# Attention over graph edges: one mirrored block in four transposed by VectorE and moved by DMA

## What was changed

Of the mirrored pairs from pair 8 to the end of the fifth group, about every fourth is "moved", 13 in all: 8, 12, 16, 21, 25, 29, 33, 37, 41, 45, 49, 53 and 57. For these VectorE transposes 32 x 32 blocks of the words into `packed32`, 16 SyncE transfers of 32 partitions x 1 KB each carry the blocks to their partitions in `slot`, and VectorE multiplies them by the edges from there; the product with the table stands four or five pairs later, in place of the next moved pair's own one (`HOST`, `GUEST`). All the mirrored edge tiles are now loaded by GpSimd's converting DMA straight into `adj_t`, three pairs ahead; `stage`, SyncE's loads and both conversions are gone. The scratch for GpSimd's descriptors grows from 2048 to 8192.

```diff
+    MOVED, HOST = moved_pairs(PAIR)
+    NORMAL = [k for k in FAR if k not in MOVED]
+    N_BEFORE = [sum(m < k for m in NORMAL) for k in range(NP + 1)]
+    M_BEFORE = [sum(m < k for m in MOVED) for k in range(NP + 1)]
+    GUEST = {HOST[k]: k for k in MOVED}
+    FAR_AT = [GUEST.get(k, k if k in NORMAL else None) for k in range(NP)]
+    ORDER = [k for k in FAR_AT if k is not None]
...
-        stage = sb("stage", [P, 2 * TILE], fp32)
         word = sb("word", [P, 2 * TILE], fp32)
         near = sb("near", [P, 2 * TILE], fp32)
         far = sb("far", [P, 2 * TILE], fp32)
+        packed32 = sb("packed32", [P, TILE], fp32)
+        slot = sb("moved_words", [P, TILE], fp32)
...
-            def load_far(k):
-
-                m = FAR_BEFORE[k]
-                sp.dma_start(stage[:, m % 2 * TILE:(m % 2 + 1) * TILE], adj_in[k + m + 1]).then_inc(s_far_in[m % 2], 16)
-
-            load_far(FAR[0])
-            load_far(FAR[1])
+            def move_blocks(k):
+
+                i = M_BEFORE[k]
+                sp.wait_ge(s_blocks, i + 1)
+                if i >= 1:
+                    sp.wait_ge(s_far_m, i)
+                for a in range(4):
+                    for q in range(4):
+                        sp.dma_start(slot[32 * a:32 * a + 32, 256 * q:256 * q + 256], packed32[32 * q:32 * q + 32, 256 * a:256 * a + 256]
+                                     ).then_inc(s_moved, 16)
+
             sp.dma_start(w_in[:, 0:D], w_neigh_in).then_inc(s_w, 16)
             sp.dma_start(w_in[:, D:2 * D], w_self_in).then_inc(s_w, 16)
             for k in range(2, NP):
-                m = FAR_BEFORE[k]
-                if PAIR[k][2] and m >= 2:
-                    sp.wait_ge(far_sem(m), m // 2)
-                    load_far(k)
+                if k in MOVED:
+                    move_blocks(k)
...
-            def convert_far(k):
+            def load_far(k):
 
                 m = FAR_BEFORE[k]
-                pool.wait_ge(s_far_in[0], (m // 2 + 1) * 16)
                 if m == FAR_BEFORE[FIRST[2]]:
 
                     pool.wait_ge(s_tab, NS - 1)
                     pool.wait_ge(s_tab_first, 1)
                     pool.wait_ge(s_mean, 1)
                     pool.wait_ge(s_wsplit, 1)
-                pool.tensor_scalar(far_adj(k, adj_tb), stage[:, 0:TILE].rearrange("p (t c) -> p t c", t=TPS),
-                                   FP8_ONE, 0.0, ALU.mult, ALU.add).then_inc(s_adjt_p, 1)
+                pool.dma_start(far_adj(k, adj_t), adj_in[k + m + 1].rearrange("p (t c) -> p t c", t=TPS)
+                               ).then_inc(s_far_in[m % 4], 16)
...
                 if k + LEAD < NP:
                     load_near(k + LEAD)
-                if k + 2 < NP and PAIR[k + 2][2] and FAR_BEFORE[k + 2] % 2 == 0:
-                    convert_far(k + 2)
+                    if PAIR[k + LEAD][2]:
+                        load_far(k + LEAD)
...
-            def convert(k):
-
-                m = FAR_BEFORE[k]
-                act.wait_ge(s_far_in[1], (m // 2 + 1) * 16)
-                if m == FAR_BEFORE[FIRST[2]] + 1:
-
-                    act.wait_ge(s_tab, NS - 1)
-                    act.wait_ge(s_tab_first, 1)
-                    act.wait_ge(s_mean, 1)
-                    act.wait_ge(s_wsplit, 1)
-                act.activation(far_adj(k, adj_tb), stage[:, TILE:2 * TILE].rearrange("p (t c) -> p t c", t=TPS),
-                               ACT.Copy, scale=float(FP8_ONE)).then_inc(s_adjt_a, 1)
...
+                    if k - 2 in MOVED:
+                        act.wait_ge(s_blocks, M_BEFORE[k - 1])
+                    elif PAIR[k - 2][2]:
+                        act.wait_ge(s_turn, N_BEFORE[k - 1])
...
-                    if k + 1 < NP and PAIR[k + 1][2] and FAR_BEFORE[k + 1] % 2 == 1:
-                        convert(k + 1)
...
+                m, n = FAR_BEFORE[k], N_BEFORE[k]
+                dve.wait_ge(s_turn, n + 1)
+                dve.wait_ge(s_far_in[m % 4], 16 * (m // 4 + 1))
+                at = ORDER.index(k)
+                if at >= 2:
+                    dve.wait_ge(s_pvt, at - 1)
                 dve.tensor_tensor(
-                    ring(far, m).rearrange("p (c t n) -> p c t n", c=2, t=TPS),
+                    ring(far, at).rearrange("p (c t n) -> p c t n", c=2, t=TPS),
                     ps[:, TURN:TURN + 2, :].rearrange("p c (t n) -> p c t n", t=TPS),
                     far_adj(k, adj_t).rearrange("p t (c n) -> p c t n", c=2), ALU.mult).then_inc(s_far, 1)
 
+            def transpose_blocks(k):
+
+                dve.wait_ge(s_elo, 2 * k + 2)
+                if M_BEFORE[k] >= 1:
+                    dve.wait_ge(s_moved, 256 * M_BEFORE[k])
+                dve.transpose(packed32[:, :].rearrange("p (a ct r) -> p a ct r", a=4, r=32),
+                              ring(word, k).rearrange("p (ct a r) -> p a ct r", a=4, r=32)).then_inc(s_blocks, 1)
+
+            def mask_moved(k):
+
+                m, i = FAR_BEFORE[k], M_BEFORE[k]
+                dve.wait_ge(s_moved, 256 * (i + 1))
+                dve.wait_ge(s_far_in[m % 4], 16 * (m // 4 + 1))
+                at = ORDER.index(k)
+                if at >= 2:
+                    dve.wait_ge(s_pvt, at - 1)
+                dve.tensor_tensor(
+                    ring(far, at).rearrange("p (c t q r) -> p c t q r", c=2, t=TPS, q=4),
+                    slot[:, :].rearrange("p (q c t r) -> p c t q r", q=4, c=2, t=TPS),
+                    far_adj(k, adj_t).rearrange("p t (c q r) -> p c t q r", c=2, q=4), ALU.mult).then_inc(s_far_m, 1)
...
+                    if FAR_AT[k] is not None:
+                        spill(FAR_AT[k])
+                    if k + 1 in NORMAL:
                         mask_far(k + 1)
+                    if k + 1 in GUEST:
+                        mask_moved(GUEST[k + 1])
+                    if k + 1 in MOVED:
+                        transpose_blocks(k + 1)
...
+                at, n = ORDER.index(k), N_BEFORE[k]
+                if k in MOVED:
+                    pe.wait_ge(s_far_m, M_BEFORE[k] + 1)
+                else:
+                    pe.wait_ge(s_far, n + 1)
+                if at >= 1:
+                    pe.wait_ge(s_spill, at)
...
-                if PAIR[k][2]:
-                    attend_far(k)
-                    if k % 2 == 0 and 3 <= k // 2 + 2 < NS:
-                        unit_transpose(k // 2 + 2)
+                if FAR_AT[k] is not None:
+                    attend_far(FAR_AT[k])
                 else:
                     attend_near(k)
-                if k + 1 < NP and PAIR[k + 1][2]:
+                if k % 2 == 0 and 3 <= k // 2 + 2 < NS:
+                    unit_transpose(k // 2 + 2)
+                if k + 1 in NORMAL:
                     turns(k + 1)
-                if PAIR[k][2]:
+                if FAR_AT[k] is not None:
                     attend_near(k)
...
+def moved_pairs(order):
+    far = [both for _, _, both in order]
+    moved, host = [], {}
+    k = 8
+    while k < len(order) and order[k][0] < 5:
+        if not far[k]:
+            k += 1
+            continue
+        at = k + 4
+        moved.append(k)
+        if order[at][0] >= 5:
+            at = min(i for i in range(at, len(order)) if not far[i])
+        host[k] = at
+        k = at
+    return moved, host
...
-    nc = _bacc.Bacc("TRN2", target_bir_lowering=False, num_devices=1, dynamic_dma_scratch_size=2048)
+    nc = _bacc.Bacc("TRN2", target_bir_lowering=False, num_devices=1, dynamic_dma_scratch_size=8192)
```

More of the change, by code:

```diff
@@ L253, in gnn_program @@
         HIGH, LOW = 1, 0
-        def far_sem(m):
-            return s_adjt_a if m % 2 else s_adjt_p
         s_x = [sem(f"x_loaded{i}") for i in range(XP)]
@@ L262, in gnn_program @@
         s_near_in = [sem(f"near_tile_loaded{i}") for i in range(4)]
-        s_far_in = [sem(f"far_tile_loaded{i}") for i in range(2)]
+        s_far_in = [sem(f"far_tile_loaded{i}") for i in range(4)]
         s_xr = sem("x_loaded_again")
@@ L288, in gnn_program @@
         s_tab = sem("table_ready")
-        s_adjt_p = sem("far_adj_by_gpsimd")
-        s_adjt_a = sem("far_adj_by_scalar")
         s_scores = sem("score_chunk_ready")
@@ L296, in gnn_program @@
         s_far = sem("far_words_masked")
+        s_blocks = sem("blocks_transposed_by_vector")
+        s_moved = sem("blocks_moved")
+        s_far_m = sem("moved_words_masked")
         s_pvd = sem("near_pair_attended")
@@ L455, in _ @@
                                ).then_inc(s_flag, 1)
+            load_far(FAR[0])
             inverse_norms(2, 3)
@@ L557, in exps @@
                     act.wait_ge(s_near, k - 1)
-                    if PAIR[k - 2][2]:
-                        act.wait_ge(s_turn, FAR_BEFORE[k - 1])
+                    if k - 2 in MOVED:
+                        act.wait_ge(s_blocks, M_BEFORE[k - 1])
+                    elif PAIR[k - 2][2]:
+                        act.wait_ge(s_turn, N_BEFORE[k - 1])
                 if general:
@@ L748, in new_rows @@
                 if s >= 1:
```

(39 more changed lines are left out.)

## The program it belongs to

```python
h = relu(layernorm(x))
cos = beta[0] * (h @ h.T) / (norm2 @ norm2.T + 1e-07)   # norm2: row norms of h
P = softmax(cos + (1.0 - adj) * -1e9, axis=1)
x = x + P @ h
h = relu(layernorm(x))
deg = clip(sum(adj, axis=1), 1.0)
out = x + h @ W_self + (adj @ h / deg) @ W_neigh
```

## Baseline

| | before |
|---|---|
| median of 3 runs | 492.41 us |
| the profiled execution's own time | 492.51 us |
| span of its trace | 490.7 us |
| TensorE busy | 466.7 us, 95% |
| VectorE busy | 276.6 us, 56% |
| ScalarE busy | 288.5 us, 59% |
| GpSimd busy | 255.8 us, 52% |
| granted TensorE clock | 0.999 of full speed |
| TensorE in the chain that ended last | 86% |
| DMA share and TensorE busy, 210 to 260 us | 0.65 and 49.95 of 50 us |

### Its profile

How to read it: one execution, slowest core, us unless ns; L and a number is a source line. 1 busy time by engine, 2 the same in 40 slices (tenths; PEclk the granted TensorE clock), 3 DMA queues, 4 the chain that set the end, 5 groups by cost and what they waited for, 6 DMA issues and landing times.

```text
span 490.7 us, 12317 instructions
## 1 busy us (share of the span) xinstructions
PE 466.7 (95%) x5200; PEld 390.5 (80%) x5200; DVE 276.6 (56%) x672; ACT 288.5 (59%) x437; POOL 255.8 (52%) x249
## 2 busy tenths in 40 slices
PE   0879999999999999999999999998998999999997
PEld 1747888888788887888878887886787888888886
DVE  6966656667565685656856675775766410122232
ACT  2999788776977768976598669777864000000000
POOL 3889777666866658765587478666662000000000
PEclk9999999999999999999999999999999999999999
DMA  8167865765787555976569647846500000000000
GB/s 248 23 74 157 160 144 114 121 150 75 135 167 144 118 80 106 185 153 116 72 126 173 117 65 137 164 68 97 74 7 1 17 7 23 23 23 23 24 23 21
DMA packets 31547, 46.05 MB, mean 94 GB/s; under 512 B 2560, under 2 KB 24320, under 8 KB 31488
## 3 DMA queue, kind: packets, MB, share of 16 engines
q0 software_dynamic: 10368, 9.44, 25.5%
q1 hardware_dynamic: 21120, 35.79, 23.2%
HBM read 71.43 MB, written 2.10 MB: 150 GB/s over the span
## 4 chain that ended last, share of the span: by engine, by line
PE 86%; DVE 5%; ACT 4%; POOL 2%; issue 1%; DMA 1%; SPq 0%; DVEq 0%; POOLq 0%; ACTq 0%
PE ps L1114 22%; PE ps L991 17%; PE ps L1002 10%; PE ps L1097 6%; PE ps L1094 6%; PE ps L1096 6%; PE ps L1069 5%; PE ps L1072 5%; PE ps L1071 5%; ACT word L566 1%; ACT ps L567 1%; DVE adj_t L655 1%; DMA x_sb<-in_x_dram 1%; POOL adj_t L398 1%; PE ps L1026 1%
## 5 line engine op out<-in xcount | busy, mean ns | idle before, releaser
L421 POOL TENSOR_TENSOR near<-word,adj_t 128x1024 f32<-128x1024 f32 x72 | 144.9, 2013 | 101.7 <-DVE word L800 98.2
L566 ACT ACTIVATE word<-ps,small 128x512 f16<-128x512 f32 x144 | 136.1, 945 | 74.3 <-PE ps L991 74.2
L800 DVE TENSOR_TENSOR word<-ps,word 128x512 f16<-128x512 f32 x144 | 106.0, 736 | 95.7 <-ACT ps L567 95.6
L1114 PE MATMUL ps<-table,adj_t 128*128 128x257 f16 x1024 | 114.7, 274 | 0.0
L991 PE MATMUL ps<-unit_t 128*128 128x512 f16 x432 | 107.2, 379 | 3.8 <-DVE word L800 2.0
L1114 PEld LDWEIGHTS ps<-table,adj_t 128*128 128x128 fp8e4 x1024 | 100.0, 98 | 13.5
L567 ACT ACTIVATE ps<-ps,small 128x512 f32<-128x512 f32 x144 | 108.0, 750 | 0.0
L1094 PE MATMUL ps<-table,near 128*128 128x129 f16 x576 | 102.6, 219 | 1.6 <-POOL near L421 1.5
L1097 PE MATMUL ps<-table,near 128*128 128x129 f16 x576 | 102.9, 222 | 0.0
L1096 PE MATMUL ps<-table,near 128*128 128x128 f16 x576 | 102.6, 219 | 0.0
L1069 PE MATMUL ps<-table,far 128*128 128x129 f16 x448 | 79.9, 219 | 0.5 <-DVE far L810 0.3
(11 more groups left out here) (86 smaller groups left out, 440.8 us busy)
## 6 DMA issues: line engine op xcount, KB each, us to landing
stage<-in_adj_dram SPq DMA_DIRECT2D x56, 512.0 KB, 4.6
adj_t<-in_adj_dram POOLq DMA_DIRECT2D x72, 128.0 KB, 4.0
x_sb<-in_x_dram SPq DMA_DIRECT2D x4, 512.0 KB, 6.3
x_again<-in_x_dram SPq DMA_DIRECT2D x7, 256.0 KB, 5.6
out_dram<-x_sb SPq DMA_DIRECT2D x7, 256.0 KB, 2.8
far<-in_x_dram SPq DMA_DIRECT2D x1, 256.0 KB, 5.0
out_dram<-x_sb SPq DMA_DIRECT2D x1, 192.0 KB, 2.0
adj_t<-in_L_gnn_W_neigh_dram SPq DMA_DIRECT2D x1, 64.0 KB, 5.7
```

Of the source, the lines that this page charges most:

```text
L421: pool.tensor_tensor(ring(near, k), ring(word, k), adj_t[:, near_adj(k)], ALU.mult).then_inc(s_near, 1)
L566: act.activation(half(word16, k, c, 0, HIGH, TPS), score(k, c), ACT.Exp, bias=exp_bias, scale=exp_scale)
L800: dve.tensor_tensor(half(word16, k, c, 0, LOW, TPS), score(k, c), half(word16, k, c, 0, HIGH, TPS), ALU.subtract).then_inc(s_elo, 1)
L1114: return pe.matmul(ps[:, agg_bank(g, t), 0:TW], adj_t[:, at:at + P], tab(b), start=(b == 0), stop=(b == T - 1))
```

## Forecast, written ahead of the run

The prediction took TensorE to bound the kernel: 492.4 us less 13 x 0.88 = 11.4 us gives 481.0, plus 1 us for stalls gives 482.0 us, range 479.5 to 495.

## Measured

The edit hardly moved the run time (-0.31%).

The changed kernel took 490.91 us (median of 20 runs, 489.57 to 493.18) against 492.38 us (20 runs, 492.23 to 492.87): ratio 0.9969, interval 0.9961 to 0.9977. It is faster by 1.5 us where 10.4 were forecast.

The account below looks back on a forecast made before the run.

Parts of the forecast that it names:

- TensorE bounds the stretch, and 13 x 0.88 = 11.4 us of its work go.: TensorE: eight fp32 transposes, 0.88 us per mirrored pair, vanish for 13 of 56 pairs, all on the path: 11.4 us.
- VectorE has about 4.3 us of work against a TensorE iteration of 4.05 us, and should catch up in the three that follow.: VectorE, iteration where mask and block transpose meet: 4.3 us against 4.05, lag made up in the next three iterations.
- The masks of the moved pairs only change their source.: VectorE's masks for the 13 moved pairs: only where they read from changes.
- The allowance of 1 us for stalls: Whole kernel: 1 us added to the 481.0 us left after removing the transposes.
- GpSimd's issue of a mirrored edge load, 1.0 to 1.5 us each: GpSimd: 56 issues of 512 pieces at 1.0 to 1.5 us; GpSimd then works 3.6 to 4.1 of each 4.7 us.
- the rival at 2.4 us and 501 us: GpSimd: issue time scales with pieces, 2.4 us each, 5.1 us a pair against 4.93, ending near 501; slower overall 0.29.
- Transfers of 4.0 to 4.5 us of 4.7: DMA engines: edge loads, mirrored loads with smaller pieces, and the moves together take 4.0 to 4.5 of each 4.7 us.
- The direction: Whole kernel: faster 0.64, same 0.07, slower 0.29.

Follow-up runs that it names:

- the kernel with the other order at pair 8: Changed kernel with attend_near(8) put behind turns(9) instead of ahead of it in TensorE's program, only in pair 8's iteration: 489.93 us, ratio 0.9955.

## Looking back

### Why the prediction was wrong

**TensorE bounds the stretch, and 13 x 0.88 = 11.4 us of its work go.** Right as to the time: of the 13 intervals between two pairs' scores that lost their transposes, 11 are 0.87 to 0.88 us shorter than with the edge loads of the change alone. TensorE's busy time fell by 9.9 us and not by 11.4; the ends of its matmuls are modelled, and where the difference lies was not isolated. With the work of VectorE's block transposes cut to a sixth as well, the kernel took 483.8 us, 8.6 below before.

**"VectorE has about 4.3 us of work against a TensorE iteration of 4.05 us, and should catch up in the three that follow."** This is the step that failed, and the main cause of the outcome: the 13 block transposes on VectorE cost 7.1 us of a gross gain of 11.4, for with their work alone cut from 1.24 to 0.21 us each the time fell from 490.9 to 483.8 us. The durations were right: one iteration, the work on one pair, asks VectorE for two low parts (each makes the low half of a score chunk's words and so frees its bank; 0.73 us each), the addition to x_sb (0.41), the mask of a moved pair (1.22) and the block transpose (1.24, where 1.22 was estimated), 4.3 us. The conclusion was not right everywhere. To catch up later VectorE must be allowed to lag, and the buffers between the engines allow little lag: three PSUM banks for the scores, two word buffers, two masked buffers. From the scores of one pair to those of the next, TensorE mostly took no longer with the full transposes than with the short ones, so VectorE did catch up there. But in four such intervals it took 1.02 to 1.05 us longer, the whole difference between the two transposes: TensorE waited for VectorE within the next pair's scores or right behind them. In three of the four, a tile of the second layer had just used one of the three score banks, so that TensorE's next score chunk needed the bank of the very low part that stood behind mask and transpose; its waits there were 1.4, 1.4 and 1.6 us.

A removed wait does not help by itself. With the transpose ahead of the mask, ScalarE's wait for it fell from 19.9 to 1.1 us and the kernel took 492.9 us; with the second low part ahead of both it took 496.6. Both orders keep the work behind the first low part, for which VectorE idles up to 2.0 us. In eight of 13 cases the block transpose had its inputs and its buffer at least 1.2 us before that low part began. Whether it would be nearly free there is open, as no run has it there.

**The masks of the moved pairs only change their source.** Eleven of 13 took 1.2 us like the others. Two took 2.31 and 1.43 us, beside a mask of GpSimd (last section); what they cost was not isolated.

**The allowance of 1 us for stalls** is the term of the sum that was mis-sized: 491.6 us with the edge loads alone, less 11.4, is 480.2; measured 490.9, so stalls of 10.7 us. The block transposes' work accounts for 7.1 of them, and the order in the iteration of the first moved pair for about 1.0. Without the transfers between partitions the kernel was 0.4 us faster, although each block transpose then had to wait for the mask ahead of it, 1.8 us in all by the profiles, so they may account for about 2 (an estimate from these two figures). Together that is nearly all of the 10.7 us, if the shares add up; no run took two of the causes away together.

**GpSimd's issue of a mirrored edge load, 1.0 to 1.5 us each; the rival at 2.4 us and 501 us.** Both too high: 0.75 us for 512 pieces against 0.60 us for 128. With the edge loads of the change alone the kernel took 491.6 us, 0.7 us less than before; the gain lies ahead of the scores of pair 8, and its cause is open. The rival, an issue that takes four times as long for four times the pieces, never came into play (its own terms, 56 x 0.17 us on top of 492.4, give 501.9).

**Transfers of 4.0 to 4.5 us of 4.7.** Right, at the low end: a mirrored edge load cost the 16 engines (0.488 x 488.2 - 0.255 x 490.7) / 56 = 2.0 us, and their share was 0.83 to 0.90 from 60 to 310 us, 3.9 to 4.2 us of 4.7. The share as such cost nothing that shows: with short block transposes the share reached 0.93, and TensorE was busy for 49.5 of 50 us in that stretch.

**The direction** was right, and 490.9 us lies within the range of 479.5 to 495, but that is luck: the range reached up to 495 with GpSimd's issue time as the risk named for a slower kernel, and the loss came from VectorE.

### What to carry to other kernels

Work moved from the bounding engine to one with a low busy share is free only if it fits into the gaps of the iteration in which it falls. Add up that iteration and count the buffers that let the engine lag. Look for iterations in which other work takes a turn in the same buffers: here three such iterations and one with a group's last rows to write paid for the transpose in full, and most paid next to nothing. The average (56% busy before) says nothing on that. When reordering only moves the wait from one engine to another, a run with the new work cut to almost nothing shows what it costs where it stands; then look for idle time in which its inputs are ready.

### What the runs showed of the hardware

```profile
125.21 2.31 DVE L826 TENSOR_TENSOR far<-moved_words,adj_t 128x1024 f32<-128x1024 f32 x1
...
299.23 1.43 DVE L826 TENSOR_TENSOR far<-moved_words,adj_t 128x1024 f32<-128x1024 f32 x1
```
```profile
124.43 2.01 POOL L428 TENSOR_TENSOR near<-word,adj_t 128x1024 f32<-128x1024 f32 x1
...
297.53 2.03 POOL L428 TENSOR_TENSOR near<-word,adj_t 128x1024 f32<-128x1024 f32 x1
```

They ended 1.08 and 1.10 us after GpSimd's, nearly as if they had begun there; the median length is 1.215 us. With the low part ahead of VectorE's mask it was the other way round: GpSimd's masks, released by that low part just as VectorE's began, grew to 2.5 to 3.0 us in nine of 72 and to 152.1 us in all from 145.1. The Trainium skill, "SBUF — State Buffer", section "Who interferes with whom", says that a VectorE instruction with two SBUF inputs contends with a GpSimd one that reads SBUF, and that the later one waits; the trace agrees with both. The mask from PSUM (L805), with one SBUF input, stayed at 1.22 us.

**Sixteen transfers took 10.4 us to issue.** The chain of waits of the changed kernel, 189 to 206 us, shows SyncE's queue spend 0.59 us on each transfer of 32 KB, and the timeline has all 16 of a pair:

```profile
189.84 10.35 SPq L355 DMA_DIRECT2D moved_words<-packed  x16
```

With some 4 us to land, these blocks arrived at 204.2 us, and the mask waited 0.37 us for them. In the profiled run of the kernel with the other order at pair 8 it waited 1.9 us, and the interval between two pairs' scores at this place was 1.4 us longer. The kernels in which the transfers were left out or had more time (transpose first, short transposes) varied by 0.1 to 0.5 us from run to run, the changed one by 3.6. That the transfers' arrival causes this spread fits all of them but was not tested by itself.
